# Two causal masks moved from TensorE to GpSimd and VectorE in a fused attention and expert block

### Which function is being tuned?

```python
scores = jnp.einsum('bhqd,bhkd->bhqk', q, k) / jnp.sqrt(jnp.float32(HEAD_DIM))
causal = jnp.tril(jnp.ones((S, S), dtype=bool))
scores = jnp.where(causal[None, None], scores, neg)
probs = jax.nn.softmax(scores.astype(jnp.float32), axis=-1).astype(x.dtype)
out = jnp.einsum('bhqk,bhkd->bhqd', probs, v)
```

### What does the change do?

`scores` and `greatest` lose their mask matmuls. After the exponential, GpSimd sets the entries above the diagonal of two of the three tiles to zero (`allowed`), and `values` waits for it. In `greatest`, VectorE adds the mask and takes the maximum in one operation per head and tile, eight of 128 by 128, and one plain reduction of the tile without a mask. ScalarE takes two PSUM copies (`rows0`, `hidden0`) that VectorE had (`rows`, `hidden`, each a copy of 128 by 256 or 88 by 256). In batch 0, steps 0 to 3 look for no maxima and steps 4 to 7 for those of two key heads each; the wait for stack 1 goes from ahead of batch 0's steps to step 4. Stack 3 is fetched once the maxima of batch 1 have arrived, and no longer after the last scores of batch 0. The constant of the second mask goes.

```diff
@@ -360,6 +359,12 @@
         def later(s, n):
             return not isinstance(s, int) or s >= n
+
+        def ahead(b, g):
+
+            if b + 1 == B:
+                return ()
+            return (2 * g - G0, 2 * g - G0 + 1)[0 if g >= G0 // 2 else 2:] if b == 0 else (g,)
         def opens(g, b):
...
@@ -466,7 +471,7 @@
                 batch_steps(sp, b, step0)
                 if b == 0:
-                    sp.wait_ge(main_done, G0 * 2)
+                    sp.wait_ge(nm_in[1], 16 * PARTS)
                     load_stack(sp, 3)
             store(0, NBLK - 1, RING[0] - 1)
...
@@ -553,9 +558,23 @@
                 pool.wait_ge(parts_out[b], PARTS_OUT)
             nc.gpsimd.memset(ks2[64:ROWS, :, :], 1.0).then_inc(ones_ready, 1)
+            pool.wait_ge(ones_ready, 3)
+
+            def allowed(s, k):
+
+                for n, half in enumerate((0, TPB)):
+                    pool.wait_ge(exp_done, s * 2 + 1 + n)
+                    if s or n:
+                        pool.wait_ge(masked, s * 2 + n)
+                    w = pr[k][:, half * R0 * P:(half + 1) * R0 * P].rearrange("p (h q) -> p h q", h=R0)
+                    nc.gpsimd.affine_select(out=w, in_=w, pattern=[[0, R0], [1, P]], compare_op=ALU.is_ge, fill=0.0, base=0,
+                                            channel_multiplier=-1).then_inc(masked, 1)
+
+            for s in range(NBLK):
+                allowed(s, s % 2)
+
             for r in range(RING[0]):
                 pool.wait_ge(y_stored[0][r], 16 * NBLK // RING[0])
-            pool.wait_ge(ones_ready, 3)
             for i in range(NT + 4):
                 if i < NT:
                     gather(0, i)
...
@@ -709,6 +728,10 @@
             def step0(b):
                 def body(s, g, k, turn):
+                    if later(s, 1):
+                        hidden0(s - 1)
+                    if follows(s, 1):
+                        rows0(s + 1)
                     gated(0, s, I0)
                     if opens(g, b):
                         maxima(b)
...
@@ -718,9 +741,22 @@
                     weigh(s, k)
                 return body
+            def rows0(j):
+                act.wait_ge(blk_T[0], j + 1)
+                if later(j, 1):
+
+                    act.wait_ge(blk_H[0], j)
+                activate(xgT[:], bank(0, D).rearrange("p (c t) -> p c t", c=DC), ACT.Copy).then_inc(blk_xT[0], 1)
+
+            def hidden0(j):
+                act.wait_ge(blk_HT[0], j + 1)
+                activate(hT[0:K0, 0:KC0, :], bank(2, KC0 * P, K0).rearrange("p (k t) -> p k t", k=KC0), ACT.Copy).then_inc(blk_hT[0], 1)
+
             maxima(0)
+            rows0(0)
             for b in range(B):
                 batch_steps(act, b, step0(b))
+            hidden0(NBLK - 1)
             drawn(NBLK - 1)
             result(0, NBLK - 1, RING[0] - 1, NBLK // RING[0] - 1)
...
@@ -1004,11 +1029,22 @@
                 dve.wait_ge(max_done, n * 2 + 1)
-                V.tensor_reduce(nm[:, 0, bass.ds(g * R0, R0)], bank(4).rearrange("p (h k) -> p h k", h=R0), AX.X, ALU.max, negate=True)\
-                    .then_inc(max_read, 1)
+                mask = const[:, C_MQ:C_MQ + P]
+                for h in range(R0):
+                    at = g * R0 + h
+                    scores = bank(4)[:, h * P:(h + 1) * P]
+                    last = V.tensor_tensor_reduce(out=scores, in0=scores, in1=mask, scale=1.0, scalar=BIG,
+                                                  op0=ALU.add, op1=ALU.max, accum_out=nm[:, 0, at:at + 1])
+                last.then_inc(max_read, 1)
                 dve.wait_ge(max_done, n * 2 + 2)
-                V.tensor_reduce(nm[:, 1, bass.ds(g * R0, R0)], ps[:, 5:7, :].rearrange("p n (h k) -> p h n k", h=R0), AX.XY, ALU.max,
-                                negate=True).then_inc(max_read, 1)
+                done.add(V.tensor_reduce(nm[:, 1, g * R0:(g + 1) * R0], bank(6).rearrange("p (h k) -> p h k", h=R0), AX.X, ALU.max))
+                done.settle()
+                for h in range(R0):
+                    at = g * R0 + h
+                    scores = bank(5)[:, h * P:(h + 1) * P]
+                    last = V.tensor_tensor_reduce(out=scores, in0=scores, in1=mask, scale=1.0, scalar=nm[:, 1, at:at + 1],
+                                                  op0=ALU.add, op1=ALU.max, accum_out=nm[:, 1, at:at + 1])
+                last.then_inc(max_read, 1)
             def maxima(b):
...
@@ -1016,11 +1052,11 @@
                 if b:
                     dve.wait_ge(nmT_done, b)
                 for pt in range(PARTS):
-                    part = V.tensor_copy(nmp[:, :, pt, :], nm[:])
+                    part = V.tensor_scalar(nmp[:, :, pt, :], nm[:], -1.0, None, ALU.mult)
                     if pt < PARTS - 1:
                         done.add(part)
                         done.settle()
-                        done.add(V.tensor_tensor(nm[:], nm[:], nmp[:, :, pt, :], ALU.subtract))
+                        done.add(V.tensor_tensor(nm[:], nm[:], nmp[:, :, pt, :], ALU.add))
                         done.settle()
                 part.then_inc(nm_ready, 1)
...
@@ -1058,24 +1094,20 @@
             def step0(b):
                 def body(s, g, k, turn):
-                    if later(s, 1):
-                        hidden(s - 1)
-                    if follows(s, 1):
-                        rows(s + 1)
                     gated(0, s, I0)
-                    if b + 1 < B:
-                        greatest(s + G0, g)
+                    for a in ahead(b, g)[:1]:
+                        greatest((b + 1) * G0 + a, a)
                     if later(s, 1):
                         normalise(s - 1)
                     values(b, s, g, k)
+                    for a in ahead(b, g)[1:]:
+                        greatest((b + 1) * G0 + a, a)
                 return body
-            rows(0)
             for b in range(B):
                 batch_steps(dve, b, step0(b))
                 if b + 1 < B:
                     maxima(b + 1)
-            hidden(NBLK - 1)
             normalise(NBLK - 1)
             def add_attention(l, i):
...
@@ -1360,21 +1392,19 @@
                 shared_up(0, SCH0, SI0, range(b * units // B, (b + 1) * units // B))
                 stacks(b)
-            def greatest(n, b, g):
+            def greatest(n, b, g, s):
                 if later(n, 1):
                     pe.wait_ge(max_read, n * 2)
                 q, k = qs[b], ks[b]
                 for t in range(TPB):
-                    if later(n, G0 + 1):
-
-                        pe.wait_ge(exp_done, (n - G0) * 2 + (t - 1))
+                    if s and s * 2 + t > 1:
+
+                        pe.wait_ge(exp_done, s * 2 + (t - 1))
                     for h in range(R0):
-                        mm(bank(4 + t)[:, h * P:(h + 1) * P], q[0:STACK, bass.ds(g * R0 + h, 1), t * P:(t + 1) * P].rearrange("p h q -> p (h q)"),
-                           k[0:STACK, bass.ds(g, 1), t * P:(t + 1) * P].rearrange("p g k -> p (g k)"), start=h == 0, stop=False)
-                    last = mm(bank(4 + t).rearrange("p (h k) -> p h k", h=R0), identb[:], maskq[:].unsqueeze(1).broadcast_to([P, R0, P]),
-                              start=False, stop=True)
+                        last = mm(bank(4 + t)[:, h * P:(h + 1) * P], q[0:STACK, bass.ds(g * R0 + h, 1), t * P:(t + 1) * P].rearrange("p h q -> p (h q)"),
+                           k[0:STACK, bass.ds(g, 1), t * P:(t + 1) * P].rearrange("p g k -> p (g k)"), start=True, stop=True)
                     if t == 0:
                         last.then_inc(max_done, 1)
                 for h in range(R0):
...
@@ -1400,13 +1430,11 @@
                     pe.wait_ge(exp_done, s * 2)
                 q, k = qs[b], ks[b]
                 for n, (kt, qt) in enumerate(((0, 0), (0, 1), (1, 1))):
-                    if n < 2 and b + 1 < B:
-
-                        pe.wait_ge(max_read, s * 2 + (2 * G0 + 1 + n))
-                    if kt == qt:
-                        mm(bank(4 + n), identb[:], maskk[:].unsqueeze(1).broadcast_to([P, R0, P]), start=True, stop=False)
+                    if n < 2 and ahead(b, g):
+
+                        pe.wait_ge(max_read, ((b + 1) * G0 + ahead(b, g)[-1]) * 2 + 1 + n)
                     last = mm(bank(4 + n).rearrange("p (h q) -> p h q", h=R0), k[0:ROWS, bass.ds(g, 1), kt * P:(kt + 1) * P].rearrange("p g k -> p (g k)"),
-                              q[0:ROWS, bass.ds(g * R0, R0), qt * P:(qt + 1) * P], start=kt != qt, stop=True)
+                              q[0:ROWS, bass.ds(g * R0, R0), qt * P:(qt + 1) * P], start=True, stop=True)
                     if n == 0:
                         last.then_inc(main_done, 1)
                 last.then_inc(main_done, 1)
...
@@ -1414,7 +1442,7 @@
             def values(b, s, k):
                 pe.wait_ge(vcur_ready, s + 1)
-                pe.wait_ge(exp_done, s * 2 + 2)
+                pe.wait_ge(masked, s * 2 + 2)
                 pe.wait_ge(nmT_ready, b + 1)
                 if later(s, 1):
...
```

(25 more changed lines are left out.)

### What does the profiler show before the change?

One profiled execution on the slowest core, in us unless ns is written; L12 is line 12 of the kernel. 1 busy time (PEld: TensorE's weight loads), 2 busy tenths in 40 slices (PEclk: granted clock), 3 DMA queues, 4 the chain that ended last, 5 costly groups with the idle time before them and its releaser, 6 DMA issues.

```text
span 540.7 us, 8266 instructions
## 1 busy us (share of the span) xinstructions
PE 414.6 (77%) x2728; PEld 270.4 (50%) x2728; DVE 340.0 (63%) x817; ACT 179.0 (33%) x415; POOL 146.9 (27%) x149
## 2 busy tenths in 40 slices
PE   3977889128999299999999996588577666666794
PEld 2633457015666166666666655344343444444562
DVE  4567848304566055665563324785776899999935
ACT  2242420003444134444445552122134444444310
POOL 2237100100000000000000006700560677777674
PEclk9997899658999599999999999587699999999998
DMA  8973766650113401111111105391121233444264
GB/s 292 432 320 133 158 165 133 127 120 32 51 40 81 91 32 48 41 44 50 50 42 53 50 30 184 89 404 53 58 98 39 68 97 100 108 108 103 74 180 142
DMA packets 53827, 61.10 MB, mean 113 GB/s; under 512 B 21505, under 2 KB 49538, under 8 KB 53026
## 3 DMA queue, kind: packets, MB, share of 16 engines
q1 hardware_dynamic: 49577, 51.26, 32.0%
q0 software_dynamic: 3072, 8.39, 4.7%
q10 hardware_dynamic: 1136, 0.92, 0.6%
HBM read 39.51 MB, written 20.84 MB: 112 GB/s over the span
## 4 chain that ended last, share of the span: by engine, by line
PE 45%; DVE 16%; DMA 12%; POOL 11%; issue 9%; ACT 3%; SPq 3%; ACTq 1%; POOLq 0%; DVEq 0%
PE ps L1325 7%; PE ps L1340 6%; PE ps L1248 5%; POOL stack L546 5%; PE ps L1425 4%; DMA xg<-xg_scratch 4%; PE ps L1408 4%; PE ps L1274 4%; POOL big L573 3%; DMA k_parts<-xg 3%; PE ps L1407 3%; DVE xnb L1197 2%; DMA xnb<-nmT 2%; DVE dots L1191 2%; PE ps L1374 2%
## 5 line engine op out<-in xcount | busy, mean ns | idle before, releaser
L546 POOL DMA_INDIRECT stack<-yg_scratch,slot x32 | 31.0, 970 | 239.5 <-DMA yg_scratch<-yb 230.7
L1325 PE MATMUL ps<-wreg,xgT 128*128 x256 | 80.6, 439 | 0.6 <-ACT xgT L792 0.6
L945 DVE COPY xgT<-ps 128x256 f32<-128x256 f32 x32 | 13.6, 424 | 92.2 <-PE ps L1325 91.4
L1340 PE MATMUL ps<-wreg,hT 88*128 (+1 forms) x192 | 55.8, 400 | 2.0 <-ACT hT L787 0.5
L573 POOL TENSOR_TENSOR big<-wreg 128x384 f32<-128x384 f32 x32 | 41.2, 1290 | 37.6 <-DVE dots L1191 20.9
L1325 PEld LDWEIGHTS ps<-wreg,xgT 128*128 128x128 f32 x256 | 45.1, 196 | 10.2 <-issue 2.3
L539 POOL DMA_INDIRECT xg_scratch<-xnb,slot x32 | 33.5, 1047 | 49.4 <-DVE slot L901 40.2
L1332 PE MATMUL ps<-const,hh 128*88 128x128 f32 (+1 forms) x96 | 22.9, 294 | 27.7 <-DVE hh L956 27.2
L1318 PE MATMUL ps<-const,xg 128*128 128x128 f32 x128 | 25.5, 282 | 22.7 <-issue 17.9
L1274 PE MATMUL ps<-xnb,front 128*128 128x512 f32 (+1 forms) x80 | 38.0, 625 | 2.5 <-DVE wreg L933 2.5
L1010 DVE TENSOR_REDUCE nm<-ps 128x4 f32<-128x1024 f32 x32 | 38.9, 1217 | 0.4 <-PE ps L1381 0.4
(11 more groups left out here) (186 smaller groups left out, 819.9 us busy)
## 6 DMA issues: line engine op xcount, KB each, us to landing
xg<-xg_scratch SPq DMA_DIRECT2D x64, 128.0 KB, 2.2
yg_scratch<-yb SPq DMA_DIRECT2D x64, 128.0 KB, 1.7
wreg<-in_w_in SPq DMA_DIRECT2D x1, 5632.0 KB
xg_scratch<-yb SPq DMA_DIRECT2D x1, 4096.0 KB, 19.1
wreg<-in_w_in SPq DMA_DIRECT2D x1, 4096.0 KB, 12.4
wreg<-in_w_out SPq DMA_DIRECT2D x1, 2816.0 KB
stack<-q_parts SPq DMA_DIRECT2D x6, 384.0 KB
wreg<-in_w_out SPq DMA_DIRECT2D x1, 2048.0 KB, 16.9
```

Of the source, the lines that this page charges most:

```text
L546: nc.gpsimd.indirect_dma_start(out=results[:, i, k, :], out_offset=None, in_=yg_dram[l], in_offset=bass.IndirectOffsetOnAxis(ap=slot[l][:, ...
L1325: last = mm(bank(1, 2 * width), xgT[:, c, :], w_in[l][:, bass.ds(e, 1), c, :].rearrange("p e n -> p (e n)"), start=c == 0, stop=c == DC - 1)
L1340: last = mm(bank(3, D), hT[0:kp, k, :], w_out[l][:, bass.ds(e, 1), k, :].rearrange("p e n -> p (e n)"), start=k == 0, stop=k == kc - 1)
```

### What were the times without the change?

| | before |
|---|---|
| time, median of 3 runs | 540.45 us (536.06 to 549.89) |
| profiled execution: its time, its span | 542.45 us, 540.7 us |
| PE busy, DVE busy | 414.6 us (77%), 340.0 us (63%) |
| ACT busy, POOL busy | 179.0 us (33%), 146.9 us (27%) |
| the 64 mask matmuls of `scores`, the 64 of `greatest` | 24.9 us, 25.1 us busy |
| a mask matmul, and its start to the start of the next matmul | 0.38 us, 0.22 us |
| second exponential to second exponential, batch 1 (208.11 to 214.19 us) | 6.1 us |
| the same in batch 3 (301.85 to 306.78 us) | 4.9 us |
| PE busy from 210 to 230 us | 19.8 of 20 us |

### Faster or slower?

The kernel now needs 8.4% more time.

| | before | after |
|---|---|---|
| time, median | 541.23 us (4 runs, 536.06 to 549.89) | 584.96 us (4 runs, 580.27 to 588.50) |
| ratio to before | | 1.084, 95% interval 1.072 to 1.096 |
| the same two kernels again, on the chip of the last two experiments | 544.44 us | 584.53 us, ratio 1.067 (1.057 to 1.077) |
| span of the profiled execution | 540.7 us | 583.2 us |
| PE busy, DVE busy | 414.6 us (77%), 340.0 us (63%) | 413.8 us (71%), 348.6 us (60%) |

The kernel became 7 to 8% slower. Some executions show a lower granted clock and a longer time than others of the same kernel; the ratios leave them out, so they are not the quotients of the medians beside them, and where a profile is of such an execution, its stretches are read at a clock near 1.00 or set beside ones with a like clock.

The account below looks back on a forecast made before the run. TensorE, never idle in batches 0 to 2, would give way to chains through other engines. Batch 0 +9, GpSimd's select +3 and stack 3 +3 made +15 on 541, less 2 for shorter chains: 553 us, range 538 to 569.

Parts of the forecast that it names:

- chains through VectorE: Steps with a search: without TensorE's masks, exponential, copies and tanh, gating, maxima and last scores set the step, 6.0 us.
- shorter chains: Whole kernel: 2 us taken off the +15 us sum of losses.
- Steps with two searches: Steps 4 to 7 of batch 0: second search comes behind the first, about 9 us a step; batch 0 +9 us.
- Steps with one search: Batches 1 and 2: a chain of 6.0 us a step, with a search of 2.6 us, so nothing much gained.
- The select on GpSimd: Batch 3: select of 512 columns takes 0.6 to 1.2 us, replacing 0.43 us of masks; +0.4 us a step, +3.
- The fetch of stack 3: The 9.16 us stall on the maxima goes; next blocks, queued behind the stack, stall instead: +3 us.
- The other side: Masked operations pipeline, selects stay hidden, steps gain 0.87 or 0.43 us, the 9 us stall goes: 515 us; faster: chance 0.12.

Follow-up runs that it names:

- the last two experiments: Masked maxima on VectorE alone, on the kernel before: 551.72 us, ratio 1.010; and the changed kernel timed again, unaltered: 584.53 us, ratio 1.067.

### Why was the prediction wrong?

**The main cause.** The kernel went from 541 to 585 us because the search for row maxima with its mask on VectorE lies in a loop that each step goes round, and because batch 0 has to go through that part of the loop twice a step. The search grew from 1.8 us (two reductions) to 2.9 us (eight masked operations with their accumulator reads, and one reduction). Its inputs wait for TensorE, and TensorE's last scores wait for the same PSUM banks. With only the mask of the maxima put back on TensorE, the changed kernel took 559.3 us, 1.025 of the kernel before, where the changed kernel has 1.067 on another chip and 1.084 in its first measurement; with only the pairing undone, seven steps of batch 0 took 46.8 us and not 60.7. With both undone and stack 3 fetched at the old point it took 545.8 us, as the kernel before did on that chip (545.3).

**Right in direction, wrong in size.** The prediction forecast slower, by chains through VectorE, and gave 553 us with 538 to 569: +12 us. The two profiles differ by 42.5 us: 19.0 in batch 0 (it put 9), 10.2 in 15 steps with one search (it put none), 5.7 at the fetch of stack 3 (3), 0.5 in batch 3 (3), and 2.8 before the second tanh and 4.3 after the last one, for which it had no term; it took 2 off for shorter chains. The terms one by one:

**Steps with two searches: the mis-sized term.** It put 9 us a step, and +9 for batch 0; a step took 11.4, and from second to ninth tanh batch 0 lost 19.0. The step between the tanhs at 160.11 and 171.05 us of the changed kernel, from its timeline:

```profile
160.82 0.34 DVE L983 SCALAR_TENSOR_TENSOR hh<-sil,ps 128x176 f32<-128x176 f32 x1
161.08 0.29 DVE L1036 CUSTOM_DVE_ANT_0 ps<-ps,const 128x128 f32<-128x128 f32 x1
...
163.84 0.15 DVE L1045 DVE_READ_ACCUMULATOR2_ANT nm<- 128x1 f32 x1
...
164.05 0.62 PE L1406 MATMUL ps<-ks,xnb 72*128 72x128 bf16 x8 [0.49 <-DVE nm L1045]
...
164.48 0.30 DVE L1036 CUSTOM_DVE_ANT_0 ps<-ps,const 128x128 f32<-128x128 f32 x1
...
168.09 1.02 ACT L722 ACTIVATE rotary<-ps 128x1024 f32<-128x1024 f32 x1 [1.35 <-PE ps L1436]
...
168.45 2.22 PE L1357 MATMUL ps<-wreg,xgT 128*128 x4
```

It has three things that the 9 us had not, or had too small:

- The searches, and the turn between them. Each search took 2.9 us where 2.6 was put. After the first search's last maximum TensorE computes the next scores into the same banks, and only then does VectorE start: the first search ended at 163.99 us and the second one began at 164.48.
- From the long exponential to tanh. The prediction's exponential, copies and tanh, 2.0 us to the end of tanh, come to 1.7 to its start. In a step with one search it was 2.07; here it is 168.09 to 171.05, nearly 3.0, as the up projection took 2.22 us for four matmuls and not 1.35.
- The clock. The granted clock over the four steps was 0.80, where it had been 1.00: part of them ran at the lower of the two levels, 1.2 GHz and not 2.4. It was still 1.00 from 148.58 to 155.08 us, while TensorE was busy for 3.88 of 6.50 us, where before the change it was busy nearly all the time (23.71 of 23.88); over the next 7 us it was 0.51. With one search a step, or with plain searches, it was 1.00 in these steps. So the longer chain opened gaps, and the gaps made TensorE's own share of the chain slower. This feedback was not in the sum. Two plain searches instead of two masked ones took 3.2 us off such a step, where one took 1.1 off a step with one search; the 1.0 us left over, about 4 us in four steps, is my estimate of what the lower clock cost here. The Trainium skill, "TensorE: Matmul & The Clock Gate", section "What's actually happening", says that the slower level is the default and that activity releases the engine from it; the trace agrees with 0.80 in these steps and 1.00 in the same ones before.

**Steps with one search.** The chain was the right one, and its sum of 6.0 us too small. The exponential, the copies and tanh took 2.38 us from first start to last end (put at 2.0), gating 0.66 (0.7), the search 2.91 (2.6), the last scores 0.70 (0.65): 6.65. With 6.0 "batches 1 and 2 gain nothing much"; 15 steps lost 10.2 us. So the shortfall lies in two links. The search was costed at 0.24 us a head, and 0.25 to 0.27 came; the rest is the hand-over between the operations and the last accumulator read. In the link through ScalarE the copy of the rows now stands between the up projection and tanh: in the step of 6.65 us it takes 252.27 to tanh at 252.55, and from exponential to tanh it was 2.07 us, where with the masked maxima alone on the kernel before it was 1.51 (226.40 to 227.91). No run put the copies back alone, so what they add to a step with masked maxima is not shown; with plain searches they added nothing.

**The select on GpSimd.** It was put at 0.6 to 1.2 us and +3 us for batch 3. It took 0.64 us, and seven steps of batch 3 lost 0.5 us. The estimate's lower end was the case.

**The fetch of stack 3.** Right in mechanism, too small in size: it forecast that the stall moves to the next blocks for +3; it moved (0.76 us left for the maxima, 15.86 us for the blocks) and that step took 5.7 us longer. With the old point put back alone, the step got 6.5 us shorter. The load of the next block was issued on SyncE's queue after the six transfers of stack 3, at 202.29 us, and had landed by 215.41. The maxima, on ScalarE's queue, took 12.9 us from the start of their issue to TensorE's next scores while the stack was on its way (192.09 to 204.99, with the old point), and 4.0 us without it (194.75 to 198.72). The Trainium skill, "DMA: Bandwidth & Descriptors", section "Queues, rings and completion order", says that on each DMA engine the descriptors of one such queue are consumed in ring order, and that an engine turns between the queues it has work for. The trace fits both, with the block that waited for the stack ahead of it and the maxima that were slowed and not stopped.

**What was not in the sum.** The part before the second tanh grew by 2.8 us: each search there came every 3.4 us and not 2.6 (the reductions of the third tile started at 97.54, 100.94 and 104.35). Over seven such distances that is more than 5 us, so a part of it was hidden. And the part after the last tanh took 4.3 us longer in the profile. Some 2 us of it start in the last step, where the copy of the hidden rows came 4.7 us after the last tanh on ScalarE and 2.6 us after it on VectorE. For the rest: the first 80 us of that part had a granted clock of 0.72 and 0.77 against 0.79 and 0.79. The masked maxima alone on the kernel before had 0.79 and 0.87 and took 220.1 us, so nothing points to them; every profile with the select and the copies on ScalarE took 227.2 us or more. Which of these two it is, beyond that one copy, no run told apart.

**The other side**, 515 us, needed TensorE to go on setting the steps. Where it did, with the three parts put back, a step fell from 5.97 to 5.60 us, nearly the 0.43 us of the one pair of masks that had gone. So the price of the masks was read rightly, and in the changed kernel none of it reached the time in the steps with a search.

### What carries over to other kernels?

Work that a full engine gives up is worth its time only as far as the next chain allows: add up the loop that goes through the new place of the work, with the latency at each hand-over, before counting the gain. An engine that falls idle between turns can also come to a lower clock, as here from 1.00 to 0.80, and lengthen the loop again. Here 0.87 us a step came off TensorE, the step's loop through ScalarE, VectorE and back was 6.65 us long, and the step had taken 6.0. And work that waits for the same buffers should not be paired in one step to leave others without: the loop takes it twice. Seven steps of batch 0 took 60.7 us with four pairs and 46.8 with one search a step.

### What did the runs show of the hardware that was not expected?

- A masked maximum of 128 columns from PSUM shows as 0.33 us plus 0.14 us for the accumulator read, and a new one starts every 0.25 us; four of them take 1.0 us and more, where one plain reduction of the same 512 columns takes 0.68. With a maximum from SBUF as the starting value it is 0.36 us and one every 0.27 us.
- GpSimd's select over 128 by 512 fp32 in SBUF took 0.64 us, 1.2 ns a column, while its product of two tensors of 384 columns took 1.28 us, 3.3 ns a column. The Trainium skill, "GPSIMD Engine Reference", section "4.1 Engine selection", puts GpSimd at roughly line rate for one input and at about twice as slow as VectorE for two. The trace agrees: GpSimd's product of two tensors of 256 columns took 0.91 us, and VectorE's sum of 256 columns, with one of its inputs in PSUM, 0.42.
- The price of one and the same operation depended on what else was there: the masked maxima cost 1% on the kernel before (6.43 us a step and not 6.0), and taking them out of the changed one gave 4 points (1.067 on one chip, 1.025 on another). There a step with one search fell from 6.65 to 5.57 us, since TensorE with one pair of masks fewer sets 5.57 and not 6.0, and a step with two from 11.4 to 8.2, with the clock back at 1.00.
